# Rank counting one group ahead and messages in pairs, in the edge scatter of a graph network

**Profile.** One profiled execution on the slowest core, in us unless ns is written; L12 is line 12 of the kernel. 1 busy time (PEld: TensorE's weight loads), 2 busy tenths in 40 slices (PEclk: granted clock), 3 DMA queues, 4 the chain that ended last, 5 costly groups with the idle time before them and its releaser, 6 DMA issues.

```text
span 4039.8 us, 81512 instructions
## 1 busy us (share of the span) xinstructions
PE 3242.6 (80%) x18125; PEld 2626.0 (65%) x18126; DVE 2028.3 (50%) x6397; ACT 1192.8 (30%) x3607; POOL 2197.0 (54%) x2586
## 2 busy tenths in 40 slices
PE   4465556677777588886997999799999999999998
PEld 3354444465666477775983444488888888888887
DVE  8943333444454377775444455344444444444443
ACT  5233233333333111111541111133323333333323
POOL 1077777777777444443224232465656565665662
PEclk9987887888888799997998999799999999999999
DMA  4044444466556566665433343432222232232231
GB/s 138 2 154 134 148 143 137 167 218 216 201 205 218 173 188 194 187 191 162 132 126 130 148 157 149 155 95 83 86 84 86 82 88 84 84 87 83 84 86 41
DMA packets 289703, 537.96 MB, mean 133 GB/s; under 512 B 47009, under 2 KB 199843, under 8 KB 283258
## 3 DMA queue, kind: packets, MB, share of 16 engines
q1 hardware_dynamic: 189130, 271.98, 21.4%
q0 software_dynamic: 100528, 265.47, 20.3%
HBM read 342.61 MB, written 208.24 MB: 136 GB/s over the span
## 4 chain that ended last, share of the span: by engine, by line
PE 36%; DVE 8%; issue 5%; DVEq 2%; POOL 1%; DMA 1%; ACT 0%; SPq 0%; ACTq 0%; POOLq 0%
PE PS L1912 8%; PE PS L1848 7%; PE PS L1784 7%; PE PS L1894 6%; PE PS L1816 2%; PE PS L1805 2%; PE PS L1789 1%; DVE R L1447 1%; DVE R L1492 1%; POOL R L720 1%; DVEq L270 1%; DVE R L1493 1%; PE PS L1797 1%; DMA hx_rows<-R 1%; PE PS L1874 1%
## 5 line engine op out<-in xcount | busy, mean ns | idle before, releaser
L602 POOL DMA_INDIRECT msgs_sorted<-R,idx x882 | 888.6, 1007 | 383.1 <-issue 184.2
L720 POOL DMA_INDIRECT R<-hx_rows,idx x882 | 841.6, 954 | 362.6 <-issue 235.1
L1640 PE MATMUL PS<-R 128*128 (+1 forms) x1764 | 535.4, 466 | 145.9 <-ACT R L763 141.3
L904 ACT ACTIVATE R<-PS,KC 128x128 f32<-128x128 f32 x1176 | 367.3, 363 | 838.9 <-PE PS L1912 838.9
L1912 PEld LDWEIGHTS PS<-R 128*128 128x128 f32 x4704 | 587.4, 192 | 41.7 <-issue 24.6
L1912 PE MATMUL PS<-R 128*128 128x128 f32 (+1 forms) x4704 | 607.0, 278 | 0.3
L1848 PE MATMUL PS<-R 128*128 128x256 f32 x1764 | 479.5, 395 | 88.2 <-DVE R L1447 68.7
L1640 PEld LDWEIGHTS PS<-R 128*128 128x128 f32 x1764 | 403.8, 237 | 224.0 <-ACT R L763 149.0
L1539 DVE SCALAR_TENSOR_TENSOR X<-PS,comb,X 128x256 f32 (+1 forms) x294 | 142.2, 484 | 607.5 <-PE PS L1894 602.5
L1848 PEld LDWEIGHTS PS<-R 128*128 128x128 f32 x1764 | 319.9, 193 | 160.6 <-DVE R L1447 68.2
L1784 PE MATMUL PS<-R 128*128 128x512 f32 x784 | 351.6, 601 | 13.7 <-DVE R L1430 11.4
(11 more groups left out here) (321 smaller groups left out, 4547.5 us busy)
## 6 DMA issues: line engine op xcount, KB each, us to landing
R<-msgs_sorted SPq DMA_DIRECT2D x98, 792.0 KB, 5.6
R<-in_dst_rows SPq DMA_DIRECT2D x147, 384.0 KB, 4.9
hx_rows<-R SPq DMA_DIRECT2D x49, 1024.0 KB, 3.9
R<-msgs_sorted SPq DMA_DIRECT2D x50, 660.0 KB, 4.6
msgs_sorted<-R,idx POOLq DMA_INDIRECT x882
R<-hx_rows,idx POOLq DMA_INDIRECT x882, 2.8
R<-routed_rows SPq DMA_DIRECT2D x105, 128.0 KB, 2.0
expert_rows<-R POOLq DMA_DIRECT2D x105, 128.0 KB, 2.0
```

The source lines that it names most:

```text
L602: pool.indirect_dma_start(msgs, bass.IndirectOffsetOnAxis(ap=idx[:, slot:slot + 1], axis=0), msg[:, slot, :], None, bounds_check=last_row, ...
L720: pool.indirect_dma_start(rows_in[:, u, :], None, hx, bass.IndirectOffsetOnAxis(ap=idx[:, u:u + 1], axis=0),).then_inc(got[u], 16)
L904: ins = nc.scalar.activation(to[:, m, :], PB[3 + at % 3][:, m * P:(m + 1) * P], ACT.Relu, bias=KC[:, k0:k0 + 1])
L1640: pe.matmul(PB[u][:, 0:D], oneh[:, U * g + u, :], XS[:, ds(b, 1), :], start=True, stop=True).then_inc(exp_done, 1)
```

**Starting point.**

| what | us |
|---|---|
| median of three runs | 4040.45 |
| the profiled execution | 4041.45 |
| span of its trace | 4039.8 |
| TensorE matmul busy | 3242.6 |
| GpSimd busy | 2197.0 |
| VectorE busy | 2028.3 |
| ScalarE busy | 1192.8 |

**Computes.**

```
norm = dinv[row_sl] * ew_sl * dinv[col_sl]
xw = h6_all @ W
msgs = xw[col_sl] * norm[:, None]
h7 = jax.ops.segment_sum(msgs, row_sl, num_segments=N) + b
h = jax.nn.relu(h7 @ W1 + b1)
out = h @ W2 + b2
```

**Change tried.** The counting of ranks becomes a step of its own (`counted`), which TensorE takes one group ahead of the expansion. Ranks go to two banks (5 and 6) in turn. The six messages of a group go in pairs, two to a bank, through the five banks 0 to 4; ScalarE waits once for each pair, and TensorE waits once for each pair, with eight or ten messages in flight in place of six.

```diff
@@ -222,7 +222,13 @@
         PS = ctx.enter_context(nc.psum_tensor("PS", [P, 8, 512], f32))
         PB = [PS[:, i, :] for i in range(8)]
         stat_junk = [PB[3 + i // 2][:, i % 2 * D:i % 2 * D + D] for i in range(4)]
-        ranks = PB[6][:, 0:(U + 1) * B].rearrange("p (u n) -> p u n", n=B)
+
+        ranks = [PB[at][:, 0:(U + 1) * B].rearrange("p (u n) -> p u n", n=B) for at in (6, 5, 6)]
+
+
+        def message_bank(g, u):
+            return PB[(U // 2 * g + u // 2) % 5][:, u % 2 * D:(u % 2 + 1) * D]
+
         tail = (T * P - E) * ROW // 48
         zero_rows = R3[0:48, 5500:5500 + tail // (2 * U)]
 
@@ -597,7 +603,7 @@
                 pool.wait_ge(idx_made, i + 2)
                 for u in range(U):
                     slot = U * g + u
-                    pool.wait_ge(msg_made, i * U + (U + u + 1))
+                    pool.wait_ge(msg_made, i * U + (U + 2 + u + 1))
                     pool.sem_inc(sends_begun, 1)
                     pool.indirect_dma_start(
                         msgs, bass.IndirectOffsetOnAxis(ap=idx[:, slot:slot + 1], axis=0), msg[:, slot, :], None,
@@ -759,8 +765,9 @@
                 act.wait_ge(scattered[g], landed + ZEROED)
                 nc.scalar.activation(msg[:, slots, D:D + 1], srcf[:, ds(tile, U)].unsqueeze(2), ACT.Copy)
                 for u in range(U):
-                    act.wait_ge(exp_done, i * U + UW + u + 1)
-                    nc.scalar.activation(msg[:, U * g + u, 0:D], PB[u][:, 0:D], ACT.Copy,
+                    if u % 2 == 0:
+                        act.wait_ge(exp_done, i * U + UW + u + 2)
+                    nc.scalar.activation(msg[:, U * g + u, 0:D], message_bank(g, u), ACT.Copy,
                                          scale=wts[:, ds(tile + u, 1)]).then_inc(msg_made, 1)
 
             def seed(n):
@@ -917,7 +924,7 @@
         def _(dve):
             ch = Chain(dve, dve_step)
 
-            for s, n in ((used, 2), (idx_made, 1), (run_made, 1), (oht_made, UW), (exp_done, UW), (msg_made, U), (row_used[0], US),
+            for s, n in ((used, 2), (idx_made, 1), (run_made, 1), (oht_made, UW), (exp_done, UW), (msg_made, U + 2), (row_used[0], US),
                          (row_used[1], US), (row2_used, UW), (extra_used, US), (extra_added, 1), (part_mm, 2),
                          (part_added, 2), (agg_ready, 2), (agg_turned, 1),
                          (agg2_added, 1), (head_added, 1), (slot_moved, 3),
@@ -1072,10 +1079,10 @@
                 made = i + 1
                 dve.wait_ge(run_made, made)
                 dve.wait_ge(ranks_mm, made)
-                nc.vector.tensor_tensor(with_run, ranks[:, 0:U, :], run[:, :].unsqueeze(1).broadcast_to([P, U, B]),
+                nc.vector.tensor_tensor(with_run, ranks[g][:, 0:U, :], run[:, :].unsqueeze(1).broadcast_to([P, U, B]),
                                         ALU.add).then_inc(with_run_made, 1)
                 dve.wait_ge(with_run_made, made)
-                nc.vector.tensor_tensor(run[:, :], run[:, :], ranks[:, U, :], ALU.add).then_inc(run_made, 1)
+                nc.vector.tensor_tensor(run[:, :], run[:, :], ranks[g][:, U, :], ALU.add).then_inc(run_made, 1)
                 nc.vector.tensor_tensor(chosen, with_run, eqs[g], ALU.mult).then_inc(chosen_made, 1)
                 dve.wait_ge(chosen_made, made)
                 dve.wait_ge(idx_made, made)
@@ -1624,20 +1631,24 @@
             mm.then_inc(w_turned, 1)
             phase_end(pe)
 
-            def expand(b, g, tile, i, landed):
+            def counted(b, g, tile, i, landed):
                 made = i + 1
                 pe.wait_ge(eqs_made, made)
-                pe.wait_ge(run_made, made)
+                pe.wait_ge(run_made, i if g else made)
                 for u in range(U):
-                    pe.matmul(ranks[:, u, :], tri_b, eqs[g][:, u, :], start=(u == 0), stop=True, skip_group_check=True)
-                    mm = pe.matmul(ranks[:, u + 1:U + 1, :], ones_b,
+                    pe.matmul(ranks[g][:, u, :], tri_b, eqs[g][:, u, :], start=(u == 0), stop=True, skip_group_check=True)
+                    mm = pe.matmul(ranks[g][:, u + 1:U + 1, :], ones_b,
                                    eqs[g][:, u, :].unsqueeze(1).broadcast_to([P, U - u, B]), start=(u == 0),
                                    stop=(u == U - 1), skip_group_check=True)
                 mm.then_inc(ranks_mm, 1)
+
+            def expand(b, g, tile, i, landed):
                 for u in range(U):
                     pe.wait_ge(oht_made, i * U + UW + U)
-                    pe.wait_ge(msg_made, i * U + u + 1)
-                    pe.matmul(PB[u][:, 0:D], oneh[:, U * g + u, :], XS[:, ds(b, 1), :], start=True, stop=True).then_inc(exp_done, 1)
+                    if u % 2 == 0:
+
+                        pe.wait_ge(msg_made, i * U + u + (2 if U // 2 * g + u // 2 < 4 else 0))
+                    pe.matmul(message_bank(g, u), oneh[:, U * g + u, :], XS[:, ds(b, 1), :], start=True, stop=True).then_inc(exp_done, 1)
 
             def part_products(b):
 
@@ -1650,9 +1661,9 @@
                                        start=(u == 0), stop=(u == UP - 1))
                     mm.then_inc(part_mm, 1)
 
-            message_groups(pe, expand, 0, HALF)
-            message_groups(pe, expand, HALF, 2 * HALF, end=part_products)
-            message_groups(pe, expand, 2 * HALF, B)
+            message_groups(pe, expand, 0, HALF, ahead=counted)
+            message_groups(pe, expand, HALF, 2 * HALF, end=part_products, ahead=counted)
+            message_groups(pe, expand, 2 * HALF, B, ahead=counted)
             phase_end(pe)
             def layer(weight, m, of, at, n, to, signal):
```

**Outcome.** Run time stayed within half a per cent, up by 0.2%.

The changed kernel takes 4049.19 us (median of 25 runs) against 4039.64 us (26 runs of the kernel before): ratio 1.002, 95% interval 1.0014 to 1.0027, or 5.7 to 10.9 us slower. The prediction was 4040 us with no change; the time lies just above its range.

A forecast was written before the change was run, and what follows sets the result against it. The prediction took saturated GpSimd, issuing 882 scatters at 1.31 us each, to bound the 1157 us scatter stage. Removing TensorE's waits added 0 us, with perhaps 1 or 2 us at the start: 4040 us, range 4031 to 4049.

The forecast's parts named there:

- GpSimd sets the stage: Scatter stage: GpSimd is saturated; 882 scatters at 1.31 us each, including its own 0.30 us issue gap, make the 1157 us.
- The sum of 0 us: Scatter stage: the change neither removes nor shortens a scatter, and TensorE's bank waits lie off the path, so 0 us.
- a saving of a third (4030 us): Scatter stage: scatters meet less VectorE work, saving a third of their roughly 30 us excess; chance of faster 0.14.
- What makes them longer: Scatters: excess over the median, 1006 against 973 ns, about 30 us over 882, seems to come from other engines' simultaneous work.
- The start: Start of the scatter stage: perhaps 1 or 2 us more, because two groups are counted before the first message.
- A delay in each block (4055 us): Scatter stage: a start delayed by some 0.3 us in each of the 49 blocks; chance of slower 0.11.

**Why the prediction was wrong.**

The prediction said: GpSimd's scatters (its indirect DMAs, 882 of them) set the length of the scatter stage, TensorE's waits do not, so shorter waits give 0 us; the time by which scatters exceed their median of 973 ns, 30 us in sum, might shift either way; 4040 us, at most 4049. The kernel took 4049.19 us against 4039.64, 9.55 us more.

- **GpSimd sets the stage: right.** In every trace of either kernel the gap before a scatter is about 0.305 us. TensorE's wait for banks (PSUM, where matmuls write) fell from 53.6 to 16.2 us between 400 and 700 us, and the gaps before the scatters did not get shorter for it.
- **The sum of 0 us: wrong, and this is the step that failed.** It said that the change makes no scatter shorter, which holds for their sum, and left out that it makes them longer in sum. The excess over 973 ns went into the sum unchanged. The prediction did say that another order can shift a part of it, but the only shift that it priced was a saving of a third (4030 us). The excess depends on where VectorE's instructions fall against the scatters, and a change in TensorE's order moves these. In the profiled pair of whole kernels the scatters' sum rose from 888.6 to 892.5 us. **Longer scatters are the main cause that the runs show:** cut to the end of this stage, the changed kernel took 1397.71 us against 1394.01, 3.7 us more; in the profiled pair of these cuts, 6.76 us apart and with the changed one the slowest of its five runs, 5.5 us were longer scatters and 1.2 us a later first scatter. The stage holds 3.7 to 5.4 us of the measured 9.55. With this part alone the time would have stayed within the stated range.
- **What makes them longer: right in kind.** The prediction guessed at work of other engines. With VectorE's one-hot comparison left out, the cut changed kernel took 1377.15 us, 20.6 us less (on another chip), with scatters 21.4 us shorter and the same gaps. This comparison makes most of the excess in both kernels, but not the difference: the excess beside it was 24.8 to 26.8 us before and 23.3 to 25.6 us changed. What grew was the excess beside VectorE's multiplication of ranks (2.5 to 3.8 us, then 4.7 to 7.1) and beside its other work (2.7 to 3.2 us, then 4.1 to 5.6).
- **The start: 1 or 2 us later, as said, but not shown to be for the reason given.** The first scatter came at 209.5 to 210.2 us in three traces before and at 210.5 to 211.8 us in four changed ones. The prediction put this down to two groups being counted before the first message; yet with counting ahead alone the first scatter came at 208.9 us, and with pairs alone at 209.2 us (one trace each). A delay in each block (4055 us) did not come: the gaps stayed.
- **Why VectorE's work moved: in part argued.** With the change TensorE idles 110.6 us in place of 32.5 ahead of the part products (24 bursts of matmuls on earlier messages, one at the end of each block in the second half of the stage), runs them in 178.1 us in place of 135.7, and VectorE waits 124.9 us in place of 85.8 for ranks, although they were to come earlier. The slow clock was not added: from 770 to 1365 us the granted clock was 0.86 in both, and it moved from the messages' expansion (5.49 us before and 2.87 us changed, at one place) to the part products. Counting ahead alone left the waits for ranks at 86.9 us and cost 1.0 us; pairs alone brought them to 123.9 us and cost 0.6 us, neither clear of the spread; together they cost 3.7 us. That late ranks make the longer scatters goes by traces alone: where VectorE waited over 120 us the scatters took 892 to 894 us, and where it waited under 97 us 889 to 891 us. Against it stand the pairs alone, with late ranks and hardly a loss by the median, and the stage ahead of 770 us, where about 1 us of the growth came while VectorE idled less for ranks. Filling TensorE's idle time with matmuls brought the bursts back to full clock but made them start late (1398.64 us), so the clock's part is open.
- **What stays open.** The stage gives 3.7 us by the cut kernels and 4.9 to 5.4 us in the whole kernel's two traces. The whole kernel lost 5.7 to 10.9 us in one set of runs and 1.2 to 8.5 us (interval 1.0003 to 1.0021) in another. Whether a few microseconds are lost behind the stage could not be settled; two kernels cut ahead of the last layer differed by 7.8 us with ranges that overlap. So the part of the loss that carried the time past 4049 us is not located.

**What to carry to other kernels.**

Where one engine issues without waiting for anyone, shorter waits on another engine win no time there. But what that engine does beside the issuing engine's instructions can make these longer or shorter, and this goes into the time. So read not only the gaps of the engine that sets the pace but the spread of its durations, and ask which instruction of which engine ran beside the long ones. Here leaving out one VectorE comparison beside GpSimd's scatters was worth 20.6 us, and taking away most of TensorE's waits won nothing.

**What was not expected of the hardware.**

- An indirect scatter of 973 ns that began 0.21 us into one VectorE comparison of 0.67 us, with nothing else of VectorE beside it, took 1.31 us. The 304 to 339 scatters of a trace beside which VectorE did nothing exceeded 973 ns by -1.0 to 0.1 us in sum.
- Deeper buffering moved the stretches of lower granted clock from one kind of matmul to another: at one place the 12 matmul records of an expansion took 5.49 us at 0.50 before and 2.87 us at 1.00 changed, and the 24 records of products behind them 5.45 us at 1.00 before and 7.53 us at 0.72 changed. From 770 to 1365 us the clock was 0.86 in both.
